# Graph-convolution kernel: counts cleared in parts during the count stage, and edges loaded behind the first eighth of the weights

## What was changed

Weights come in five pieces of 1, 1, 2, 2 and 2 steps instead of four of 2, and the three edge arrays are issued behind the first piece. Before the count stage only the first 374 columns of `adj` are cleared, relation 0 by ScalarE and relation 1 by DVE. ScalarE clears the other 900 in three parts of 300, both relations, one relation in each of tiles 1 to 6; DVE waits for them at the start of each turn of its loop (`adj_rest`). GpSimd clears nothing. The choice of branch has three more conditions, that the edges have not run past what is cleared. Tile 0 of the PE has two warming matmuls where there were four, and turns the bounds and the edges at steps 2, 4 and 5 instead of 5, 6 and 7. The other branch is rewritten too, and is not taken here.

```diff
-QK = 4
+PIECES = ((0, 1), (1, 2), (2, 4), (4, 6), (6, 8))
+C0, CS = 374, 300
...
         def load_w(eng, q):
-            ks = slice(q * KD // QK, (q + 1) * KD // QK)
+            ks = slice(*PIECES[q])
...
         def zeros(n):
-            return zero[:, 0:1].broadcast_to([P, n])
+            return zero[:, 0:1].rearrange("p (a b) -> p a b", a=1).broadcast_to([P, T, n])
...
             load_x(0, 0)
             load_w(sp, 0)
-            load_w(sp, 1)
             for a, d, done in ((dst_i, dst, dst_in), (src_i, src, src_in), (typ_i, typ, typ_in)):
                 sp.dma_start(a[:], d.rearrange("(g e) -> g e", g=G)).then_inc(done, 16)
-            load_w(sp, 2)
-            load_w(sp, 3)
+            for q in range(1, len(PIECES)):
+                load_w(sp, q)
             load_x(1, 1)
...
-            for r, b in [(1, b) for b in range(7, T)] + [(0, 8), (0, 9)]:
-                for q in range(4):
-                    cols = slice(q * (ND // 4), ND if q == 3 else (q + 1) * (ND // 4))
-                    ins = pool.tensor_copy(adj[:, r, b, cols], zeros(cols.stop - cols.start))
-            ins.then_inc(adj_zero, 1)
...
-            def filled(b):
-                return act.activation(adj[:, 0, b], zeros(ND), ACT.Copy)
+            def filled(r, cols, n):
+                return act.activation(adj[:, r, :, cols], zeros(n), ACT.Copy)
...
-            def tile_of_1(t, v, uses, last):
+            def tile_of_1(t, v, uses, last, cleared=None):
...
                     weigh(0)
+                if cleared is not None:
+                    filled(1 - v, bass.ds(cleared, CS), CS).then_inc(adj_rest, 1)
                 evacuate(t, v)
...
-            filled(0)
+            filled(0, slice(0, C0), C0).then_inc(adj_zero, 1)
...
             squares(0, 0)
             root_of(0, 0)
-            for b in range(1, 8):
-                ins = filled(b)
-            ins.then_inc(adj_zero, 1)
...
-            with act.Fori(0, T // 2 - 1) as i:
-                tile_of_1(i * 2 + 1, 1, i * 32 + 64, False)
-                tile_of_1(i * 2 + 2, 0, i * 32 + 64, False)
+            with act.Fori(0, T // 2 - 2) as i:
+                tile_of_1(i * 2 + 1, 1, i * 32 + 64, False, i * CS + C0)
+                tile_of_1(i * 2 + 2, 0, i * 32 + 64, False, i * CS + C0)
+            for t in (T - 3, T - 2):
+                tile_of_1(t, t % 2, 32 * ((t + 1) // 2) + 32, False)
...
-            warm(4, 5)
+            warm(2, 5)
             for u in range(KD):
...
-                if u % 2 == 0:
-                    pe.wait_ge(w_in[u // 2], 48)
-                if u == 5:
+                for q, ks in enumerate(PIECES):
+                    if u == ks[0]:
+                        pe.wait_ge(w_in[q], 48)
+                if u == 2:
                     pe.wait_ge(bounds_ready, 1)
...
-                if u == 6:
+                if u == 4:
                     pe.wait_ge(lows_ready, 1)
                     turn_edges(0, e_low)
+                if u == 5:
+                    pe.wait_ge(edges_ready, 1)
+                    turn_edges(1, e_code).then_inc(edges_ps, 1)
                 if u == KD - 1:
                     pe.wait_ge(xs_in[1], 32)
                     turn(0, 1)
-                    pe.wait_ge(edges_ready, 1)
-                    turn_edges(1, e_code).then_inc(edges_ps, 1)
                 products(u, 0)
...
-            for b in range(7):
-                ins = dve.tensor_copy(adj[:, 1, b], zeros(ND))
-            ins.then_inc(adj_zero, 1)
+            dve.tensor_copy(adj[:, 1, :, 0:C0], zeros(C0)).then_inc(adj_zero, 1)
...
+            dve.scalar_tensor_tensor(gaps[0:1, 2 * NG + NS:2 * NG + NS + 3], iota_r[0:1, 7:20:6], 50.0,
+                                     ends[0:1, 0, 4 * UG - 1:12 * UG:4 * UG], ALU.mult, ALU.subtract)
             sift(dve.scalar_tensor_tensor(gaps[0:1, NG + NS:2 * NG + NS], ends[0:1, 0], float(W - 1), ends[0:1, 1], ALU.add, ALU.subtract))
-            dve.tensor_reduce(signs[0:1, 1:2], gaps[0:1, NG + NS:2 * NG + NS], AX.X, ALU.min)
-            sift(dve.tensor_reduce(signs[0:1, 0:1], gaps[0:1, 0:2 * NG + NS], AX.X, ALU.min))
+            sift(dve.tensor_reduce(signs[0:1, 0:1], gaps[0:1, 0:2 * NG + NS + 3], AX.X, ALU.min))
...
-            dve.wait_ge(adj_zero, 3)
+            dve.wait_ge(adj_zero, 2)
...
                 with dve.Fori(0, T // 2 - 1) as i:
-                    tile_of_1(i * 2 + 1, 1, i * (2 * UG), 0, UG, adj)
-                    tile_of_1(i * 2 + 2, 0, i * (2 * UG) + UG, UG % 2, UG, adj)
+                    dve.wait_ge(adj_rest, i * 2 + 2)
+                    tile_of_1(i * 2 + 1, 1, i * (2 * UG), 0, UG, placed)
+                    tile_of_1(i * 2 + 2, 0, i * (2 * UG) + UG, UG % 2, UG, placed)
```

More of the change, by code:

```diff
@@ L77, in stack @@
             return got, base
-        (adj, ident, eps0, epsc, xt, seln, bign, rs0, zero, rc), base = stack(top[0], [
+        (adj, ident, eps0, epsc, xt, bign, rs0, zero, rc), base = stack(top[0], [
             ("adj", [P, R, T, ND], F32R), ("ident", [128, 128], F32), ("eps0", [P, 1], F32),
-            ("epsc", [P, 1], F32), ("xt", [P, D], F32), ("seln", [1, 2], I32), ("bign", [1, 2], I32), ("rs0", [P, 1], F32), ("zero", [P, 1], F32), ("rc", [P, 2, 2], F32)])
+            ("epsc", [P, 1], F32), ("xt", [P, D], F32), ("bign", [1, 2], I32), ("rs0", [P, 1], F32), ("zero", [P, 1], F32), ("rc", [P, 2, 2], F32)])
         y_base = base
@@ L183, in graph_kernel @@
         xs_in = (x_even, x_odd)
-        w_in = [sem(f"w_in{q}") for q in range(QK)]
+        w_in = [sem(f"w_in{q}") for q in range(len(PIECES))]
         lnw_ps, lnw_set, lows_ready, far_copied, far_ready, warm_set, bounds_ready, bounds_ps = (
@@ L192, in graph_kernel @@
         iotas, adj_zero, small_set = sem("iotas"), sem("adj_zero"), sem("small_set")
+        adj_rest = sem("adj_rest")
         prep, edges_ready, edges_ps, codes_ready = (sem("prep"), sem("edges_ready"), sem("edges_ps"),
@@ L887, in _ @@
             with pe.If(big > 0):
[L888 to L893, removed]
+                with pe.Fori(0, NW * G) as i:
+                    pe.wait_ge(s_onehots, i + 1)
+                    count(0).then_inc(s_counts_mm, 1)
                 pe.wait_ge(adj_done, 1)
@@ L1066, in _ @@
         def _(dve):
-            for s in (hT_hi, h_done, z_b, y_split, y_split, counts_free, counts_free):
+            for s in (hT_hi, h_done, z_b, y_split, y_split, counts_free, counts_free, adj_rest, adj_rest):
                 dve.sem_inc(s, 1)
@@ L1181, in low_part, with place, tile_of_1 @@
                                          ALU.mult, ALU.subtract).then_inc(y_split, 1)
-            def tile_of_1(t, v, g0, odd, rows, adj):
+            def place(base, b, q, placed, done):
+                if placed:
+                    cols = adj[:, :, :, bass.ds(base[q], W)]
+                    dve.tensor_tensor(cols, cols, window(b, q), ALU.add).then_inc(done, 1)
+                else:
+                    dve.sem_inc(done, 1)
+            def tile_of_1(t, v, g0, odd, rows, placed):
                 base = bases(g0)
@@ L1194, in tile_of_1 @@
                     dve.wait_ge(counts_free, g + 2)
-                    place = adj[:, :, :, bass.ds(base[0], W)]
-                    dve.tensor_tensor(place, place, window(b, 0), ALU.add).then_inc(first_added, 1)
+                    place(base, b, 0, placed, first_added)
                     lows(g + 2, b)
                     dve.wait_ge(first_added, g + 1)
-                    place = adj[:, :, :, bass.ds(base[1], W)]
-                    dve.tensor_tensor(place, place, window(b, 1), ALU.add).then_inc(counts_free, 1)
+                    place(base, b, 1, placed, counts_free)
                     codes(g + 2, b, edge[:, 1]).then_inc(onehots, 1)
@@ L1203, in tile_of_1, with counted @@
                         base = bases(g + 1)
-            def counted(adj):
+            def counted(placed):
                 with dve.Fori(0, T // 2 - 1) as i:
-                    tile_of_1(i * 2 + 1, 1, i * (2 * UG), 0, UG, adj)
-                    tile_of_1(i * 2 + 2, 0, i * (2 * UG) + UG, UG % 2, UG, adj)
-                tile_of_1(T - 1, 1, (T - 2) * UG, 0, G - (T - 2) * UG, adj)
+                    dve.wait_ge(adj_rest, i * 2 + 2)
+                    tile_of_1(i * 2 + 1, 1, i * (2 * UG), 0, UG, placed)
+                    tile_of_1(i * 2 + 2, 0, i * (2 * UG) + UG, UG % 2, UG, placed)
+                tile_of_1(T - 1, 1, (T - 2) * UG, 0, G - (T - 2) * UG, placed)
             def far_counted():
@@ L1215, in far_counted @@
                 dve.wait_ge(onehots, G + 2)
-                dve.tensor_scalar(seln[0:1, 0:1], signs[0:1, 1:2], 0.0, None, ALU.is_lt).then_inc(far_ready, 1)
-                dve.tensor_copy(miniF[:], mini[:]).then_inc(far_ready, 1)
+                dve.wait_ge(far_copied, 1)
+                dve.tensor_scalar(farC[:], farC[:], float(W), None, ALU.add).then_inc(far_ready, 1)
+                dve.tensor_scalar(miniF[:], mini[:], -float(W), None, ALU.add).then_inc(far_ready, 1)
```

(22 more changed lines are left out.)

## The computation

```python
def rgcn_conv(x, edge_index, edge_type, W_rel, W_root, bias):   # x: 1250 x 1024, W: 1024 x 286, two relations
    src, dst = (edge_index[0], edge_index[1])
    h_src = x[src]
    out = x @ W_root + bias
    for r in range(NUM_REL):
        w = (edge_type == r).astype(x.dtype)
        msg = h_src @ W_rel[r] * w[:, None]
        sums = jax.ops.segment_sum(msg, dst, num_segments=N)
        cnt = jax.ops.segment_sum(w, dst, num_segments=N)
        out = out + sums / jnp.maximum(cnt, 1.0)[:, None]
    return out

norm_x = t5_layer_norm(hidden_states, ln_weight)
y = jax.nn.elu(rgcn_conv(norm_x, edge_index, edge_type, W_rel, W_root, conv_bias))
y = y @ wo_weight
...
# then a three-layer GIN encoder over the same edges (agg = segment_sum(h[src], dst)), a decoder, layer norms
```

## Where the time went without the edit

| | before |
|---|---|
| median of three runs | 594.02 us (593.95 to 594.37) |
| the profiled execution, its own time | 594.06 us |
| its span in the trace | 592.0 us |
| PE busy | 571.5 us (97%) |
| DVE busy | 391.1 us (66%) |
| ScalarE (ACT) busy | 213.9 us (36%) |
| GpSimd (POOL) busy | 100.8 us (17%) |
| DMA busy share, 5 to 20 us | 1.06 to 1.09 |
| DMA busy share, 30 to 40 us | 0.01 |

### Its profile

The page is one execution under the profiler, slowest core; times in us unless marked ns, Lnnn a source line. Parts: engine busy times, 40 slices in busy tenths (PEclk is TensorE's granted clock), DMA queues, the critical chain, the costliest instruction groups (busy, mean ns, idle before and its releaser), DMA issues.

```text
span 592.0 us, 8385 instructions
## 1 busy us (share of the span) xinstructions
PE 571.5 (97%) x2584; PEld 394.8 (67%) x2584; DVE 391.1 (66%) x1002; ACT 213.9 (36%) x456; POOL 100.8 (17%) x90
## 2 busy tenths in 40 slices
PE   7899999999999999999999999999999999999992
PEld 3555555555567767675888888877877867455540
DVE  8888988888967788888513330018748667755554
ACT  7622233322212555553412221012223133366554
POOL 8300000000000000003075413401202230132230
PEclk9999999999999999999999999999999999999997
DMA  8500111111022212127410000600100100021123
GB/s 249 160 18 20 35 35 35 35 35 35 0 53 62 47 36 70 35 72 202 150 44 0 1 0 1 215 8 1 37 0 0 36 1 0 2 69 60 45 69 104
DMA packets 20848, 30.73 MB, mean 52 GB/s; under 512 B 5393, under 2 KB 15107, under 8 KB 20816
## 3 DMA queue, kind: packets, MB, share of 16 engines
q1 hardware_dynamic: 20662, 30.07, 17.2%
q10 hardware_dynamic: 154, 0.26, 0.1%
HBM read 25.20 MB, written 5.12 MB: 51 GB/s over the span
## 4 chain that ended last, share of the span: by engine, by line
PE 86%; DVE 4%; DMA 2%; issue 2%; DVEq 2%; SPq 1%; ACT 1%; POOL 0%
PE banks L729 14%; PE banks L929 12%; PE banks L1015 12%; PE banks L846 12%; PE banks L816 5%; PE banks L715 5%; PE banks L951 4%; PE banks L941 4%; PE banks L875 4%; PE banks L877 4%; PE banks L856 3%; PE banks L1005 3%; PE banks L820 2%; DVEq L1169 1%; DMA w_all<-in_L_gnn_W_rel 1%
## 5 line engine op out<-in xcount | busy, mean ns | idle before, releaser
L729 PE MATMUL banks<-w_all,xnT 128*125 128x429 f32 x320 | 129.1, 526 | 1.3 <-DMA w_all<-in_L_gnn_W_rel 1.3
L729 PEld LDWEIGHTS banks<-w_all,xnT 128*125 128x125 f32 x320 | 53.8, 188 | 31.8 <-issue 30.8
L846 PE MATMUL banks<-hT,w_s 128*128 128x250 f32 x320 | 68.7, 375 | 0.1
L846 PEld LDWEIGHTS banks<-hT,w_s 128*128 128x128 f32 x320 | 60.2, 189 | 8.9 <-issue 1.9
L875 PE MATMUL banks<-y_hi,adj 125*125 125x288 f32 x200 | 55.2, 304 | 0.6 <-DVE small L1240 0.6
L715 PEld LDWEIGHTS banks<-oh_code,oh_low 125*128 125x128 bf16 x320 | 30.4, 97 | 36.8 <-issue 29.3
L877 PE MATMUL banks<-y_lo,adj 125*125 125x286 f32 x200 | 53.5, 294 | 0.0
L377 POOL TENSOR_SCALAR xh<-x_first,small 125x1024 f32<-125x1024 f32 x6 | 7.4, 1243 | 250.9 <-DVE adj L1268 250.8
L1159 DVE TENSOR_TENSOR oh_code<-iota_c,edge 125x880 bf16<-125x880 f16 x82 | 50.0, 610 | 0.0
L1324 DVE TENSOR_SCALAR hT<-banks,g_c,b_c 128x125 f32<-128x125 f32 x60 | 19.4, 399 | 45.0 <-PE banks L831 45.0
L929 PE MATMUL banks<-adj,h_hi 125*128 125x250 f32 (+1 forms) x180 | 48.1, 366 | 0.0
(11 more groups left out here) (192 smaller groups left out, 914.5 us busy)
## 6 DMA issues: line engine op xcount, KB each, us to landing
xt<-in_x SPq DMA_DIRECT2D x15, 448.0 KB
out_x<-ot SPq DMA_DIRECT2D x9, 448.0 KB
w_s<-in_L_gnn_W SPq DMA_DIRECT2D x5, 512.0 KB, 6.3
w_all<-in_L_gnn_W_rel SPq DMA_DIRECT2D x8, 286.0 KB, 7.4
xn<-in_x SPq DMA_DIRECT2D x5, 448.0 KB
wd_s<-in_L_gnn_Wd SPq DMA_DIRECT2D x1, 2048.0 KB, 14.3
w_all<-in_L_gnn_W_root SPq DMA_DIRECT2D x4, 286.0 KB, 6.2
wo_s<-in_L_gnn_wo_weight SPq DMA_DIRECT2D x1, 1024.0 KB, 6.5
```

What stands on the lines that cost most here:

```text
L729: ins = pe.matmul(pb[0:P, 2 + 2 * v + n, 0:FH], xnT[:, u], w_all[:, u, n * FH:(n + 1) * FH], start=(u == 0), stop=(u == KD - 1))
L846: ins = pe.matmul(pb[:, 4 + f % 2, 0:2 * P], w1_s[:, k, f * 128:(f + 1) * 128], hT[:, k], start=(k == 0), stop=(k == KD - 1))
```

## Measured

Change in run time: -0.42%.

| | before | after |
|---|---|---|
| median | 593.63 us (592.80 to 594.37, 6 runs) | 590.92 us (590.76 to 591.84, 6 runs) |
| ratio to before | | 0.9958, 95% interval 0.9945 to 0.9972 |
| the profiled execution, its own time | 594.06 us | 590.85 us |
| its span | 592.0 us | 589.0 us |
| DVE / ScalarE / GpSimd busy | 391.1 / 213.9 / 100.8 us | 385.1 / 223.1 / 88.5 us |

The account below looks back on a forecast made before the run. The opening decides, the PE working tile 0 behind weight loads and then bounding the count stage: 14.06 + 3.15 + 8.38 - 0.49 = 25.10 us to first counts, 0.3 us later, summing to 594.3; predicted 594.1 us, range 592.7 to 595.4.

Parts of the forecast that it names:

- The clears are off this path before and after: Opening and count stage: clears delay nothing the PE waits for; 2.8 us per 3,000-element clear fits ScalarE's waits up to 7.2 us.
- The PE's waits for one-hots come from DVE's own pace and stay: Count stage: the PE's waits for one-hots, 2.8 us in all, are set by DVE's pace and remain unchanged.
- Steps 2 and 3 land at 14.06 us: Tile 0's opening: these weights need bytes landing at 6.46 + 7.6 = 14.06 us; the steps began soon after 12.17 before.
- the way to be faster: Opening of tile 0: weights of steps 2 and 3 landing near 12.5 us would give 592.7 us.
- The PE stood 0.49 us before the first counts for the edge arithmetic; that goes: End of tile 0: edges loaded earlier move their arithmetic away, removing the PE's 0.49 us wait before the first counts.
- The sum: Opening, start of first counts: 14.06 + 3.15 + 8.38 - 0.49 = 25.10 us, 0.3 us later than before.

## Afterwards

### Why the prediction was wrong

The measured gain, 2.5 us by the ratio, comes with the half of the change that cuts and moves the clears, but not from the time that the clears take. That half, timed alone in two runs with the loads in their old order, took the kernel to 0.9967 and 0.9965 of the time before, some 2.0 us, against 0.9958, 0.9966 and, with DVE's opening clear in seven instructions, 0.9967 for the whole change. Its traces show where: the count stage, from the first counts to DVE's write that ends the counting, lasts 146.6 us instead of 147.5, and from ScalarE's last activation to the end of the span it takes 4.0 us instead of 4.66. Together that is 1.6 us. The remaining 0.4 us is not located; the ratios' intervals are wider than it. The second part comes from two tiles of ScalarE's loop that the change writes out, as the trace of a kernel with this edit alone shows. In the first part, 0.34 us comes with one register instruction less in DVE's count loop, and the rest, some 0.6 us, with a stall in DVE's loop that is gone and whose cause is not known. The forecast had put both parts at nothing.

- **"The clears are off this path before and after": right, and the forecast stopped there.** ScalarE's clears amid the count stage take 2.72 us (2.8 was estimated) and fit into its waits. Short clears do free DVE for the edges at 7 us instead of 12 us, and with the early loads alone DVE's old clears stand in the way: the PE waited 1.17 us for DVE's bounds, and the kernel took 593.53 us against 593.02. But the times show no gain from that path.
- **"The PE's waits for one-hots come from DVE's own pace and stay": this step failed.** They come from DVE's pace, but the change altered the pace. The 2.8 us also held the 0.49 us ahead of the first counts, so that this wait was counted twice; the stage's own waits fell from 2.3 to 0.9 us, and the stage by 1.0 us. I had read DVE's loop as unchanged since its vector operations are. The new wait against `i*2+2` lets one register instruction go in the odd tiles. With such a wait alone in the kernel before, the PE's waits in the odd tiles went and the stage fell from 147.54 to 147.20 us; the time did not move (0.9997, 0.9987 to 1.0007). The other 0.6 us lies in the even tiles, where the PE's four waits fell from 1.54 to 0.90 us in total. At one place of DVE's loop the kernel before stands still for 0.41 us in tile 2 and 0.17 us in tiles 4, 6 and 8, and the changed kernel for 0.05 us. This stall moved when six instructions ahead of the loop were taken out of the old program, and six more did not bring it back into the new one (146.46 us). Its cause is not settled; that it comes with clears being out of the opening, or with DVE's other changes ahead of the loop, was not tried alone. ScalarE's clears in the stage are not it: tiles 7 and 8 have none, and from tile 6 to tile 8 the changed kernel takes the same 32.7 us as from 4 to 6, where the kernel before took 32.9 us both times.
- **The last output was not in the forecast at all.** Unrolling ScalarE's tiles 7 and 8 in the kernel before, with no clear and no load moved, cut the stretch after the last activation from 4.66 to 4.04 us. So this part comes from the unrolling; in all six traces of kernels with these tiles written out the stretch is 3.98 to 4.06 us, and in the four without 4.65 to 4.7. Why the position of ScalarE's instructions sets it no run shows. The timed runs of the unrolling alone (ratio 0.9994, 0.9984 to 1.0004) neither confirm nor exclude the 0.6 us.
- **"Steps 2 and 3 land at 14.06 us": mis-sized.** The term was the landing of the last edge array in the old order, taken as the landing of the same bytes in the new one. The weights of these two of the eight steps released the PE at 12.52 us, and at 12.35 and 13.01 us in two further traces of the changed kernel (one of them with DVE's opening clear in seven instructions). So what the forecast had named as the way to be faster, a landing near 12.5 us, did happen; but with the old loads the time was the same. The Trainium skill, "DMA: Bandwidth & Descriptors", under "Why a DMA increments its semaphore by 16 and not by 1", says that a DMA runs on up to 16 engines which finish independently. No run here tells the engines apart; the traces show equal bytes complete at 14.06 us in the one order and by 12.52 us in the other.
- **"The PE stood 0.49 us before the first counts for the edge arithmetic; that goes": it did not go.** The changed kernel's one-hots were made by 20.94 us, and ScalarE's copy `farC`, which the PE also waits for, ended at 22.99 us; the PE still began the counts 0.50 us after its products had ended at 22.96. In 0.45 us of that it waited for nothing that the profile shows. The sum with the measured landing, 12.52 + 3.15 + 8.38 - 0.49 = 23.56 us, comes near the measured 23.46 by luck: the gap stayed, and the PE's work from step 2 to the end of its products took 10.44 us where the sum had 11.04.
- **The opening of the kernel before, with steps 2 and 3 begun at 12.17 us and the first counts at 24.81, was one draw of several.** With the old loads the first counts started at 23.50, 23.70, 23.90, 24.30, 24.81 and 24.94 us in six traces, as the weight pieces landed early or late. With the new loads and the short clears it was 23.29, 23.46 and 23.95 us. The means differ by 0.6 us, in favour of the new loads with the short clears, but on one chip the whole change took 591.37 us and the clears half alone 591.24 us. A gain of the load half under some 0.6 us is neither shown nor excluded; of the 1.35 us between the first two traces more than half was the draw.

The range, 592.7 to 595.4 us, held only what the opening could do; the gain came from the count stage and the last output, which the forecast had put at nothing.

### What to carry to other kernels

Where the PE waits a little for another engine once in every tile, that engine's register instructions and the gaps between them are part of the critical chain. A change that leaves its vector operations alone but touches its loop, its waits or its address arithmetic is costed there; here one register instruction was worth 0.1 us in each of four tiles. A landing time read from one trace is one draw of several, and no bound for other orders of the same loads: look at the opening in several executions before a sum is built on it. And the end of a program deserves a look of its own, as the stretch behind the last activation changed by 0.6 us through an edit to tiles that run some 400 us earlier.

### What the runs showed of the hardware

- The same three instructions of DVE (`e_blk`, 500 elements) took 0.55 to 0.69 us each while GpSimd and ScalarE cleared, and 0.41 or 0.42 us with GpSimd idle and ScalarE not clearing. The first of DVE's three rows in the run with the old clears and the new loads, then in the changed kernel:

```profile
13.13 0.69 DVE L1103 TENSOR_SCALAR e_blk<-src_i 80x500 f32<-80x500 int32 x1
```

```profile
8.81 0.41 DVE L1096 TENSOR_SCALAR e_blk<-src_i 80x500 f32<-80x500 int32 x1
```

  The Trainium skill, "GPSIMD Engine Reference", section "Specifications", says that GpSimd shares its SBUF interfaces with VectorE, with contention for DVE instructions in a 2-port perf mode or with two SBUF inputs. These rows fit it, but do not prove it: ScalarE cleared in the same kernel as GpSimd, and in which mode the three instructions ran no run shows. The PE did not wait for them in either kernel.
- A stall of 0.12 us (0.36 us in the first turn) recurs at one place of DVE's loop in every turn, and moves when instructions ahead of the loop are removed. What stands behind it no run here shows.
- The stretch from ScalarE's last activation to the end of the span is 0.6 us shorter, and the issue of its last two stores takes 1.12 us instead of 1.30, when two earlier tiles of its loop are written out.
